# One core, eight pairs of sequences: first normalisation, last pair's end and slot tables rewritten

**Profiler page.** One profiled execution on the slowest core, in us unless ns is written; L12 is line 12 of the kernel. 1 busy time (PEld: TensorE's weight loads), 2 busy tenths in 40 slices (PEclk: granted clock), 3 DMA queues, 4 the chain that ended last, 5 costly groups with the idle time before them and its releaser, 6 DMA issues.

```text
span 772.1 us, 31777 instructions
## 1 busy us (share of the span) xinstructions
PE 693.4 (90%) x14160; PEld 383.7 (50%) x14160; DVE 562.9 (73%) x1079; ACT 475.1 (62%) x1200; POOL 294.7 (38%) x366
## 2 busy tenths in 40 slices
PE   5678879999999999999999999999999999999871
PEld 4444445554555545554655545554555445555631
DVE  6488656867867777867867777867868786777547
ACT  2376675686557765686557765686557766576220
POOL 1143021620665037521665027531665127310804
PEclk8799989999999999999999999999999999999996
DMA  4000000000000000000000000000000000000000
GB/s 161 0 3 3 2 2 3 3 3 2 4 17 3 3 3 17 3 3 3 4 17 3 2 3 18 3 3 2 4 16 3 3 3 17 3 3 3 3 14 14
DMA packets 9448, 7.22 MB, mean 9 GB/s; under 512 B 8672, under 2 KB 8800, under 8 KB 9184
## 3 DMA queue, kind: packets, MB, share of 16 engines
q1 hardware_dynamic: 9312, 5.20, 2.3%
HBM read 3.10 MB, written 2.10 MB: 7 GB/s over the span
## 4 chain that ended last, share of the span: by engine, by line
PE 59%; DVE 22%; ACT 8%; POOL 5%; issue 5%; DMA 1%; SPq 0%; DVEq 0%; ACTq 0%; POOLq 0%
PE m_bank L420 24%; PE s_bank L393 18%; DVE nmax L726 8%; ACT p L623 6%; PE f_bank L487 4%; PE s_bank L405 3%; PE s_bank L522 2%; PE s_bank L533 2%; DVE y L911 2%; DVE e2t L897 2%; DVE st L743 2%; POOL y L270 1%; PE s_bank L466 1%; DVE xc L792 1%; PE s_bank L457 1%
## 5 line engine op out<-in xcount | busy, mean ns | idle before, releaser
L623 ACT ACTIVATE p<-s_bank,nmax 128x512 f32<-128x512 f32 x512 | 347.6, 688 | 202.0 <-DVE nmax L726 200.4
L726 DVE TENSOR_REDUCE nmax<-s_bank 128x1 f32<-128x512 f32 x512 | 326.3, 682 | 95.3 <-PE s_bank L393 94.2
L393 PE MATMUL s_bank<-kf,g 64*64 64x512 f32 x2048 | 267.8, 605 | 26.2 <-ACT p L623 23.2
L420 PEld LDWEIGHTS m_bank<-p,woz 128*32 128x32 f32 x8192 | 219.1, 111 | 109.4 <-issue 109.0
L420 PE MATMUL m_bank<-p,woz 128*32 128x128 f32 x8192 | 252.7, 276 | 6.5 <-POOL woz L972 6.5
L972 POOL TENSOR_TENSOR woz<-cst,rz 128x256 f32<-128x256 f32 x128 | 76.9, 622 | 302.4 <-DVE rz L732 302.4
L393 PEld LDWEIGHTS s_bank<-kf,g 64*64 64x64 f32 x2048 | 62.4, 132 | 137.6 <-ACT p L623 68.3
L623 ACT ACTIVATION_READ_ACCUMULATOR p<-s_bank,nmax 128x1 f32 x512 | 104.0, 203 | 0.0
L738 DVE STREAM_TRANSPOSE m<-m_bank 128x512 f32<-128x512 f32 x64 | 45.7, 714 | 29.8 <-PE m_bank L420 28.9
L991 POOL TENSOR_TENSOR st<-st,power 128x8 f32<-128x8 f32 x24 | 39.5, 1648 | 62.4 <-DVE st L753 62.4
L270 POOL TENSOR_TENSOR y<-y,gt 128x768 f32<-128x768 f32 x30 | 44.2, 1475 | 35.7 <-DVE y L911 35.7
(11 more groups left out here) (110 smaller groups left out, 489.7 us busy)
## 6 DMA issues: line engine op xcount, KB each, us to landing
tower_out<-o SPq DMA_DIRECT2D x16, 128.0 KB, 2.6
cst<-consts SPq DMA_DIRECT2D x1, 1166.0 KB, 8.6
e2t<-ids SPq DMA_DIRECT2D x1, 896.0 KB, 6.1
cst<-consts SPq DMA_DIRECT2D x1, 544.0 KB, 4.2
cst<-consts SPq DMA_DIRECT2D x1, 288.0 KB, 6.3
e2t<-ids SPq DMA_DIRECT2D x1, 128.0 KB, 2.5
cst<-consts SPq DMA_DIRECT2D x1, 3.5 KB, 2.2
```

The costliest lines, as they stand in the source:

```text
L393: last = pe.matmul(double[half(q), 512 * r:512 * r + 512], g[half(r), a // 2 % 2, a % 2, first:first + 64], kf[half(r), par, a // 4, :], s ...
L420: last = pe.matmul(m_bank[quarter(r), 128 * n:128 * n + 128], woz[:, kept, 2 * mm + hh, 32 * oh:32 * oh + 32], keys[:, r, :, :], start=(mm ...
L623: nc.scalar.activation(p[:, 8 * kept + c % 8, :], bank("S", i, c - r)[:, 512 * r:512 * r + 512], ACT.Exp, bias=nmax[:, c % 16:c % 16 + 1], ...
L726: nc.vector.tensor_reduce(nmax[:, c % 16:c % 16 + 1], bank("S", i, c - r)[:, 512 * r:512 * r + 512], AX.X, ALU.max, negate=True).then_inc( ...
```

**Old kernel.**

- time, median of 3 runs: 774.73 us (772.41 to 774.84)
- profiled execution: 773.92 us, span 772.1 us
- granted TensorE clock, mean: 0.976
- TensorE busy: 693.4 us (90%)
- VectorE, ScalarE, GpSimd busy: 562.9, 475.1, 294.7 us
- L897, second expert layer out of the bank, VectorE: 48 passes, 745 ns each
- L911, third expert layer's bias, VectorE: 32 passes, 955 ns each
- L623, exponential, ScalarE: 512 passes, 688 ns each

**Task.**

```python
x = fourier(ids)                                   # 24 features per token
h = layernorm(relu(x @ W1 + b1) @ W2 + b2) * gamma + beta + 0.1 * (x @ Wres + bres)
a = layernorm(h)                                   # C = 64
q = (a @ Wq.T).reshape(b, s, H, KD).transpose(0, 2, 1, 3)
kc, v = einsum('bsc,oc->bos', a, Wk), einsum('bsc,oc->bos', a, Wv).reshape(b, s, KD)
attn = softmax(einsum('bhsd,bdt->bhst', q, kc) / sqrt(8))
ctx = einsum('bhst,btd->bhsd', attn, v).transpose(0, 2, 1, 3).reshape(b, H * KD, s)
h = h + einsum('bcp,oc->bop', ctx, Wo).transpose(0, 2, 1)
f = layernorm(h)
p = softmax(relu(f @ rw1 + rb1) @ rw2 + rb2)       # 6 experts
top_w, top_i = top_k(p, 2); w = softmax(top_w)
y_e = relu(relu(f @ E1_e + b1_e) @ E2_e + b2_e) @ E3_e + b3_e
out = h + sum over the two chosen e of w_e * y_e
```

**Patch.** The first pair's preparation no longer copies the tokens out of the bank: the mean and the centring read the bank, gamma is multiplied before the deviation is there, and beta is added to the residual part. The last scaling is divided between VectorE and GpSimd anew. The first pair's values are computed in slot 20 of its attention. The last pair's product with the values is cut into three parts, of which the first stands in slot 63 of the last attention; its last set of weights over the sums is made on VectorE. In the last pair the second expert layer leaves the bank on ScalarE, the third layer's bias is added by TensorE (`lead` has a 1 in the first row of each half), and the sum over experts of two of the four parts is a reduction on VectorE. `hatt` is replaced by `h` there. The seventh pair's feed-forward part has a table of its own, `Z`; `P`, `F` and `L` have other slots. The products on the zeroed tile are 24 and 8 ahead of the first pair instead of 12 and 12, and the 8 ahead of the last product with the values are gone.

```diff
-WARM0, WARM, WARM_FIN, WARM_T = 12, 12, 8, 20
+WARM0, WARM, WARM_T = 24, 8, 20
 
 FOUR_AT, FOUR_SINE, FOUR_WEIGH = (2, 8, 14, 20, 26, 32, 38, 44, 50), 56, 56
 
+
+V_FIRST, V_FIRST_ACT = 20, 21
+
 A = {'Q': 11, 'RZ': 7, 'PV': (12, 15), 'MT': 15, 'G': 11}
...
- 'H1_ACT': 4,
- 'TOK': (8, 10),
+ 'H1_ACT': 5,
+ 'TOK': (7, 8),
...
-F = {'FIN': (10, 10, 12, 14),
+F = {'FIN': (8, 12, 13, 14),
...
+Z = {'FIN': (11, 11, 11, 11),
+ 'LN': 11,
+ 'SQ': 16,
+ 'LN2': 19,
+ 'T': 23,
...
+ 'Y': (41, 45, 47, 54),
+ 'Y_DVE': (41, 44, 47, 55)}
+
+
+L = {'FIN0': 63,
+ 'FIN1': 10,
+ 'FIN2': 12,
+ 'LN': 15,
...
+ 'E2': (37, 42, 46),
+ 'E2_ACT': (31, 34, 42),
+ 'Y': (49, 49, 52, 55),
+ 'Y_DVE': (53, 59, 60, 60)}
...
+        def over_sums(eng, ops, i, a):
+
+            eng.wait_ge(rzd, HH * i + a + 1)
+            kept = (HH * i + a) % KEPT
+            for n in range(2):
+                four = slice(4 * n, 4 * n + 4)
+                ops.tensor_tensor(
+                    woz[:, kept, four, :].rearrange("q (m h) c -> q m h c", h=2),
+                    k("wo").rearrange("q (m c) -> q m c", m=4)[:, 2 * n:2 * n + 2, :].unsqueeze(2).to_broadcast([128, 2, 2, C]),
+                    rz[:, kept, four].rearrange("q (m h) -> q m h", h=2).unsqueeze(3).to_broadcast([128, 2, 2, C]),
+                    ALU.mult).then_inc(wozd, 1)
...
+            def fin_part(n):
+
+                i, par = PAIRS - 1, (PAIRS - 1) % 2
+                heads, cols = ((slice(0, 8), slice(0, 256)), (slice(8, 12), slice(256, 384)),
+                               (slice(12, 16), slice(384, 512)))[n]
+                pe.wait_ge(mtd, HH * i + HH - 2 + n)
+                if n == 0:
+                    pe.wait_ge(gate, GATE * (i - 1) + 2)
+                for jj in range(4):
+                    for b2 in range(2):
                         for q in range(2):
-                            last = pe.matmul(double[half(q), 512 * r:512 * r + 512], k("wv")[half(r), half(q)],
-                                             kf[half(r), par, r, :], start=True, stop=True)
-                    last.then_inc(v_ps, 1)
+                            last = pe.matmul(f_bank[quarter(2 * b2 + q), cols], v[:, par, b2, jj, quarter(q)],
+                                             m[:, b2, heads, jj, :], start=(jj == 0), stop=(jj == 3), skip_group_check=True)
+                last.then_inc(fin_parts, 1)
...
+                        if f is L:
+
+                            for c in range(2):
+                                for q in range(2):
+                                    pe.matmul(double[half(q), 512 * c:512 * c + NE * C], k("lead")[half(c), :],
+                                              k("e3b")[half(c), :], start=True, stop=False, skip_group_check=True)
...
+                    if not nxt and slot == L["FIN0"]:
+                        fin_part(0)
 
 
             body(PAIRS - 1, 1, True, False)
             for slot in range(SLOTS):
                 products(PAIRS, slot, False, True)
-                if slot == L["FIN"][0]:
-                    pe.wait_ge(gate, GATE * (PAIRS - 2) + 2)
-                    warm(WARM_FIN, f_bank)
...
+                    if f is L and slot == f["E2_ACT"][e]:
+                        act.wait_ge(e2_ps, EP * i + e + 1)
+                        for r in range(2):
+                            last = nc.scalar.activation(e2t[:, 2 * e + r, :], bank("E2", i, e)[:, 512 * r:512 * r + 512],
+                                                        ACT.Relu, bias=k("e2b")[:, 2 * e + r:2 * e + r + 1])
+                        last.then_inc(e2_sb, 1)
...
+                    if not prev and slot == V_FIRST_ACT:
+                        for c in range(2):
+                            values_out(0, 0, c)
...
+            def first_prep(slot):
+
+                both = bank("TOK", 0)[:, :].rearrange("q (t c) -> q t c", t=8)
+                gamma, beta = (k(x).unsqueeze(1).to_broadcast([128, 8, C]) for x in ("gamma", "beta"))
+                if slot == P["LNA"]:
+                    dve.wait_ge(tok_ps, 1)
+                    mean(0, 0, both[:, :, 0:C])
+                    centred(0, both[:, :, 0:C])
+                    nc.vector.scalar_tensor_tensor(out=tok[:, :, C:], in0=both[:, :, C:], scalar=0.1, in1=beta,
+                                                   op0=ALU.mult, op1=ALU.add).then_inc(tok_sb, 1)
+                if slot == P["LNA2"]:
+                    rstd(0, 0)
+                    nc.vector.tensor_tensor(tok[:, :, 0:C], xc[0][:, :, :], gamma, ALU.mult).then_inc(h_sb, 1)
+                    dve.wait_ge(ln_step[0], 2)
+                    dve.wait_ge(h_sb, 1)
+                    nc.vector.tensor_tensor(xc[0][:, :, :], tok[:, :, 0:C], wide(st[0][:, 4, :]),
+                                            ALU.mult).then_inc(ln_step[0], 2)
+                if slot == P["LNB"]:
+                    dve.wait_ge(ln_step[0], 4)
+                    dve.wait_ge(tok_sb, 1)
+                    nc.vector.tensor_tensor(h[:, 0, :, :], xc[0][:, :, :], tok[:, :, C:], ALU.add).then_inc(h_sb, 1)
+                    dve.wait_ge(h_sb, 2)
+                    mean(1, 0, h[:, 0, :, :])
+                    centred(1, h[:, 0, :, :])
+                if slot == P["LNB2"]:
+                    rstd(1, 0)
+                    dve.wait_ge(ln_step[1], 2)
+                    nc.vector.tensor_tensor(xn[:, :, 0, :], xc[1][:, :, :], wide(st[1][:, 4, :]),
+                                            ALU.mult).then_inc(xn_half, 1)
+                    nc.vector.tensor_tensor(xn[:, 4:8, 1, :], xc[1][:, 4:8, :],
+                                            st[1][:, 4, 4:8].unsqueeze(2).to_broadcast([128, 4, C]),
+                                            ALU.mult).then_inc(ln_step[1], 1)
...
+            def outputs(i, j, src):
+
+                yt, s2, two = y[:, j % 2, :, :, :], ys[:, j % 2, :, 0, :], slice(j, 8, 4)
+                dve.wait_ge(gated, i + 1)
+                dve.wait_ge(y_pool, 4 * W_SUM * i + (W_LAST if j == 2 else 0))
+                if j == 3:
+                    dve.wait_ge(y_dve, 2)
+                nc.vector.tensor_tensor(yt, src, gt[:, 8, two, :].unsqueeze(3).to_broadcast([128, 2, NE, C]),
+                                        ALU.mult).then_inc(y_sb, 1)
+                if j % 2:
+                    dve.wait_ge(y_sb, 4 * i + j + 1)
+                    nc.vector.tensor_reduce(s2, yt.rearrange("q t e c -> q t c e"), AX.X, ALU.add).then_inc(y_dve, 1)
+                    dve.wait_ge(y_dve, j)
+                    dve.wait_ge(stored, 32 * i)
+                    nc.vector.tensor_tensor(o[:, two, :], s2, h[:, 1, two, :], ALU.add).then_inc(y_dve, 1)
...
+                        if found == LAST:
+                            over_sums(dve, nc.vector, *found)
```

More of the change, by code:

```diff
@@ L73 @@
  'LN2': 17,
- 'T': 23,
+ 'T': 22,
  'T_ACT': 21,
- 'R': 25,
- 'R_ACT': 28,
+ 'R': 24,
+ 'R_ACT': 27,
  'L': 33,
[L79 to L84, removed]
+ 'GATE': (34, 37, 37, 45, 45, 53, 57),
+ 'GATE_ACT': (34, 49),
+ 'E1': (37, 45, 52),
+ 'E1_ACT': (36, 45, 52),
+ 'E2': (41, 47, 55),
+ 'E2_DVE': (41, 47, 55),
  'Y': (57, 61, 63, 63),
  'Y_DVE': (57, 61, 63, 63)}
[L89 to L105, removed]
+Z = {'FIN': (11, 11, 11, 11),
[3 more added lines that the diff above has]
+ 'T': 23,
+ 'T_ACT': 23,
+ 'R': 26,
+ 'R_ACT': 25,
+ 'L': 28,
+ 'GATE': (28, 29, 32, 34, 36, 38, 42),
+ 'GATE_ACT': (27, 36),
+ 'E1': (28, 35, 36),
+ 'E1_ACT': (28, 34, 37),
+ 'E2': (33, 37, 38),
+ 'E2_DVE': (33, 37, 38),
+ 'Y': (41, 45, 47, 54),
[4 more added lines that the diff above has]
+ 'LN': 15,
+ 'SQ': 0,
+ 'LN2': 19,
+ 'T': 17,
+ 'T_ACT': 4,
+ 'R': 27,
+ 'R_ACT': 6,
+ 'L': 31,
+ 'GATE': (28, 31, 41, 41, 43, 46, 48),
+ 'GATE_ACT': (26, 39),
+ 'E1': (27, 33, 40),
+ 'E1_ACT': (12, 27, 32),
+ 'E2': (37, 42, 46),
+ 'E2_ACT': (31, 34, 42),
+ 'Y': (49, 49, 52, 55),
+ 'Y_DVE': (53, 59, 60, 60)}
 def at(slot, offset, i):
@@ L124, in prep @@
         for name, first in (("H1", P["H1"]), ("TOK", P["TOK"][0]), ("T", P["T"]), ("V", P["V"])):
-            if slot == first:
+            if slot == first and not (name == "V" and kk == 0):
                 order.append((name, kk))
@@ L154, in ring_order @@
                 prep(i + 1, slot)
+            if i == 0 and slot == V_FIRST:
+                order.append(("V", 0))
             if i:
-                ffn(i - 1, slot, F)
+                ffn(i - 1, slot, F if i + 1 < PAIRS else Z)
     for slot in range(SLOTS):
@@ new lines, in weighted_sum, with plain_sum @@
+        def weighted_sum(pool, ops, j, base):
+            yt, two = y[:, j % 2, :, :, :], slice(j, 8, 4)
+            ops.tensor_tensor(yt, yt, gt[:, 8, two, :].unsqueeze(3).to_broadcast([128, 2, NE, C]),
+                              ALU.mult).then_inc(y_pool, 1)
+            pool.wait_ge(y_pool, base + 1)
+            plain_sum(pool, ops, j, base + 1, hatt)
+        def plain_sum(pool, ops, j, base, after):
+            yt, s2, two = y[:, j % 2, :, :, :], ys[:, j % 2, :, :, :], slice(j, 8, 4)
```

(74 more changed lines are left out.)

94 lines of the change are left out of this document (38 added, 56 removed).

**Predicted.** The eight pairs were taken as bound by TensorE, with most gain at the two ends. Slots -1.5, head -3.4, end -5, -2.7, -1.2, -2.5 and -3.7 sum to -20.0, taken as -17.5: 757.2 us, range 750 to 765.

**Effect.** Run time went down by 2.4%.

The changed kernel took 755.37 us (median of 4 runs, 754.01 to 756.28) against 773.65 us before (median of 4); the ratio is 0.9762 with a 95% interval of 0.9737 to 0.9788. The profiled executions took 773.92 us (span 772.1) and 755.78 us (span 754.0), 18.1 us apart.

A forecast was written before the change was run, and what follows sets the result against it.

The forecast's parts named there:

- The output's sum: Behind the last product: four weightings, two reductions and two additions take 8.4 us instead of two rounds' 756.3 to 768.4, -3.7.
- The second expert layer on ScalarE: Kernel's end: passes of 0.745 us each on VectorE cut through the gating; on ScalarE both run side by side, -2.5 us.
- The wait for GpSimd's weights: Last pair: last products wait from 716.77 to 725.81 us; seventh pair pulled forward and weights on VectorE give -5 us.
- The product with the values in parts: Last pair: of 3.62 us behind the last turn only a quarter is left, -2.7 us; dropping the warming gives -1.2.
- The steady pairs: Steady pairs, bound by TensorE with small waits: new slots can win or lose a few us, counted as -1.5.
- The rival: New slots make TensorE wait twice as long for exponentials: adds 21.1 us, about 778 us; slower given 0.03.
- The first pair: Head: copy, beta-like pass and gamma leave the chain, value copies move, scaling is split: 4.4 us, about 1 back, -3.4.
- the clock: First slices: more warming ahead may lift the granted clock (0.8 to 0.9); left unpriced.
- Some of the tail comes back through ScalarE: Tail: ScalarE must do six more passes, so the summed gain was cut from -20.0 to -17.5 us.

**Why the prediction was right in sum, and which steps were wrong.**

Forecast were 757.2 us, 750 to 765, and the kernel took 755.37. The main cause of the 18.1 us between the two traces is the last pair's end, 11.7 us of them: its output is summed faster (4.4 us, and the kernel took 759.79 us with the old way of summing put back), its second expert layer no longer cuts through the gating on VectorE (757.90 us with it back; the stretch from the product with the values to the output became 2.9 us shorter, 1.7 of them by this), and a part of its product with the values fills a wait and the product needs no warming ahead of it (4.4 us with what stands beside it; 757.93 us with the product whole and the warming back). The new slots of the six steady pairs gave 5.2 us (761.22 us with the old slots), the first pair 1.2. That the sum came so near is in part luck: large errors at the last pair, the slots and the first pair cancelled.

**The output's sum: right.** Forecast was -3.7, to 8.4 us, for four weightings, two reductions and two additions in place of bias, weighting and additions in two rounds; it went from 12.12 to 7.76 us, -4.4. Four weightings at the 1.48 us that the prediction read are 5.9 us, which leaves 2.5 for the rest. In the trace a weighting takes 0.96 us, as it now reads the bank, and two reductions (1.53 and 1.46) and two additions (0.3 each) take 3.6: the two errors partly cancelled.

**The second expert layer on ScalarE: right.** Forecast was -2.5 for taking its six passes out of VectorE's gating; with them back on VectorE the kernel took 757.90 us, 2.5 more (1.7 ahead of the output and 0.8 in it). The prediction had no term for the new order of the routing's products, which stand ahead of the first expert layer's now; another 1.2 us came ahead of the output, probably by that, but no run has it alone.

**The wait for GpSimd's weights: wrong size.** The prediction read that the last scores ended at 716.77 and the weights at 725.81 us, and took 5 us of it as gain. These were times of the chain, and the chain ran over GpSimd: the pair's last scores end at 720.37 and do not stand on it. TensorE itself had products queued and was idle for only 2.13 us. With the seventh pair in the steady slots and the weights on GpSimd again, the kernel took 756.45 us, 1.1 more than the changed kernel, as the first part of the product with the values then lay in the wait and left 0.27 us of it. The step that failed is taking the distance between two pieces of the chain as idle time of the engine that bounds.

**The product with the values in parts: about the right size (-3.9), half of it for the wrong reason.** The prediction said that only a quarter of the product's 3.62 us would be left behind the last turn, -2.7. But TensorE is the bound, and the parts together take as long as the whole: 1.73 and 1.93 us on the chain. What they gain is that the first part lies where TensorE would wait for the last weights: with the product whole again that wait came back with 1.81 us, even with the weights on VectorE. The other 2.0 us are the warming products, for which the prediction had 1.2. Together with the weights' step, -8.9 us were forecast here and -4.4 came: the same idle time had been counted twice, once as GpSimd's and once as the product's.

**The steady pairs: too small.** "-1.5" for the slots of the six steady pairs was a guess from a wait that was thought small. TensorE waited for exponentials 21.1 us ahead of score products and 8.0 ahead of queries; in the changed kernel 12.5 and 3.1 of it were gone, and 7.4 of other waits had come. A pair went from 87.20 to 86.34 us, TensorE's busy time in it staying at 83.6 and 83.7. With the old slots in the changed kernel a pair takes 87.2 again, and the kernel 761.22 us. The rival, that the new slots make the waits grow by 21.1 us, did not happen.

**The first pair: the passes right, the clock missed.** Forecast was -3.4, and -1.2 came. The passes went as forecast: copy, gamma and beta left the chain and the first tokens were ready 2.4 us earlier. But the change also cut the warming products ahead of the keys from 12 to 8, and behind them TensorE idled for 1.99 us. From 27.0 to 37.2 us the granted clock was then 0.50, the lower of its two levels (1.2 GHz), where before it had been 0.95 on average over this stretch, and the first 24 score products took 5.40 us instead of 2.81. The Trainium skill says, under "TensorE: Matmul & The Clock Gate", Part 1, that the default state of this clock is the throttled one and that activity releases it. The trace agrees as far as that: the granted clock was 0.50 while TensorE had no product (16.8 to 20.5 us) and for most of the eight warming products, and 1.00 from 23.6 us, before it fell again at 27.0. With twelve products instead of eight and nothing else changed the kernel took 752.65 us, and the head to the second pair was 4.2 us shorter than before instead of 1.2. Of these 3.0 us, 1.3 are there by the ninth exponential; the other 1.7 go with a later drop of the clock, at 78 us, that this execution did not have, and which the twelve products were not shown to prevent. The prediction looked only at the products that the change adds at the very start, not at the four that it takes away ahead of the keys, and left the clock unpriced.

**"Some of the tail comes back through ScalarE": did not happen.** 2.5 us were taken off the gain, as ScalarE must do six more passes in the tail (the first pair's loss was already counted). Taking these passes away from ScalarE made the kernel 2.5 us slower, so it had room. This discount, the doubled count at the last pair and the small figure for the slots cancelled: the head gave 2.2 us less than forecast, the last pair to the end of its product with the values 4.5 less, the rest of the end 1.1 more, the slots 3.7 more.

**What to carry to other kernels.**

The distance between two pieces of the chain is not the idle time of the bounding engine; read that engine's own gap ahead of the work in question (2.13 us here, where the chain showed 9), and count it once, whatever number of edits could fill it. Cutting the last piece of work into parts makes nothing shorter, but a part that is ready earlier can be laid into a wait that can't be removed. When warming products are counted anew, look at the engine's idle time between them and the first real products too, not only at their number at the start: with four more of them in 2.0 us of idle time ahead of the first keys the kernel took 2.7 us less, and the ninth exponential came 1.3 us earlier. Whether their number or the idle time counts was not separated.

**What the runs showed of the hardware.**

- The same head code met the clock in different ways. Four executions with 8 warming products ahead of the keys (the changed kernel, and those with the old slots, with the second layer on VectorE, and with the seventh pair and last weights as before) had the lower clock from about 17 to 24 us, from 27 to 37 and again for 3.4 us at 78; two others (with the old way of summing the output, and with the whole product with the values) had it from about 16 to 36 us in one piece and not at 78, began their exponentials 0.7 us later (34.91 against 34.17) and yet reached the second pair 0.7 to 1.0 us earlier (119.61 and 119.29 against 120.30). What chooses between the two was not tried, so a difference of 1 us between single executions says nothing here.
- In the run with twelve products the drop at 78 us was missing too. From the ninth exponential to the second pair it took 76.0 us, as the two without that drop did (76.3 and 75.9), and the changed kernel 77.7; so 1.7 of its 3.0 us go with the missing drop and 1.3 with the stretch from 27 to 37 us. That the earlier warming prevents the later drop is not shown, as the two runs above missed it without it.
- A drop to the lower level for 6.8 us at 106 to 110 us stands in every one of these traces. TensorE was busy for 15.24 of the 20 us from 100 to 120 us, in the kernel before as after, and in the changed kernel it waited 4.76 us for an exponential there, to 109.93 us; no run was aimed at it.
- 256 elements a lane of weights over sums took GpSimd 618 ns and VectorE 422 ns. The Trainium skill, under "GPSIMD Engine Reference", Performance versus the Vector engine, has GpSimd 1.96 times slower for an addition of 2048 elements; here, for a product of 256 elements with broadcast operands, it is 1.46 times.
- VectorE's product with the broadcast weights took 0.96 us for 768 elements a lane out of the bank, and 1.47 to 1.56 us out of a tile in SBUF while GpSimd worked beside it. GpSimd alone is not the difference: one of the passes out of the bank (743.85 us) ran beside GpSimd's addition and took 0.96 us too. That addition, of 384 elements, took GpSimd 1.00 us there, and 1.59 us where VectorE's passes beside it read tiles only. A pass out of a tile without GpSimd beside it was not tried.
